# Two layers on eight cores: loads asked for earlier, mean pieces dealt to other units, last attention steps regrouped

## The chip, the cores and the metric

One Trainium2 chip, 8 cores, each running the same program on one of eight sequences (2048 tokens, 2048 features). The metric is the device time in microseconds of the slowest core. The kernel before takes 2622.2 us, median of three runs (2619.76 to 2622.54).

## The reference, cut to what matters

```python
def attn(x):                      # 16 query heads, 4 key/value heads of 128
    q, k, v = x @ Wq.T, x @ Wk.T, x @ Wv.T
    q, k = rotary(q), rotary(k)   # q * cos + rotate_half(q) * sin
    qf, kf = elu(q) + 1, elu(k) + 1
    # causal linear attention, by position s
    state += kf_s outer v_s;  z += kf_s
    out_s = (qf_s @ state) / (qf_s @ z + 1e-6)
    return out @ Wo.T

def quantize(w):
    gamma = mean(abs(w))
    return clip(round(w / (gamma + 1e-8)), -1, 1)

def ffn(x):                       # hidden size 5632
    hidden = sigmoid(x @ quantize(w1).T) * (x @ quantize(w2).T)
    return hidden @ quantize(w3).T

x = x + layernorm(attn(layernorm(x)))
x = x + layernorm(ffn(layernorm(x)))
```

## The kernel before

Tokens go in 16 tiles of 128 rows. The first stage ("x") normalises each x tile on VectorE, transposes it on TensorE and makes V; then 80 feature units ("u") make K and Q in blocks of 128 features by 512 tokens, with the rotation and the elu behind each, and 64 attention steps run 22 units behind them. Seven more steps ("t") finish attention, mixed with the output projection of tile 0; the projection stage ("b") does tiles 1 to 15, with a layernorm, the residual and a second layernorm behind each. Then the feed-forward layer works by 88 strips of w1 and w2 (four units of 16 matmuls each), and last by 16 token tiles against w3. Weights of attention and the halves of w1 and w2 rows whose absolute means are wanted come as "pieces" of 512 KB through one ring of four buffers, in a fixed order: a piece is loaded when the one four before it is used, by ScalarE ("A": a cast, or a sum of absolute values) or VectorE ("D": a sum), at the place in the order that the class Pieces gives it. The first strips of the feed-forward layer are loaded when the last piece is used, and their signs need the threshold made from the mean of w1.

Of the kernel before, what the change touches and what calls it, by code (L numbers as in the profile page):

```python
# [16 lines left out]
S, D, HD = 2048, 2048, 128  # L17
NT = 16
HFF = 5632
NHC = HFF // 128  # L20
NW = HFF * D
EPS_LN, EPS_ATT, EPS_Q = 1e-5, 1e-6, 1e-8
NU = 80
# [28 lines left out]
class Pieces:  # L52
# [3 lines left out]
    def __init__(self):  # L56
        self.rows = []
        self.at = {}
        self.cnt = []
        self.cast = {}  # L60
        tot = {"A": 0, "D": 0}
        gam = iter(range(88 + 2 * NW2A))

        def put(place, eng, kind, idx):
            n = len(self.rows)
            self.rows.append((eng, kind, idx))
            self.at.setdefault(place, []).append(n)
            tot[eng] += 1
            self.cnt.append(dict(tot))
            if kind != "gam":  # L70
                self.cast[(kind, idx)] = tot[eng]

        def gamma(place, engs):
            for e in engs:
                k = next(gam, None)
                if k is not None:
                    put(place, e, "gam", k)

        for c in range(8):
            put(("x", 0), "A", "wv", c)  # L80
        for i in range(1, NT):
            if i >= 12:
                put(("x", i), "A", "wk", 2 * (i - 12))
                put(("x", i), "A", "wk", 2 * (i - 12) + 1)
        for r in range(NU):
            strip = None
            if 13 <= r < 17:
                strip = r - 13
            elif 29 <= r < 33:
                strip = 4 + r - 29  # L90
            elif 45 <= r < 49:
                strip = 8 + r - 45
            elif 56 <= r < 60:
                strip = 12 + r - 56
            if strip is not None:
                put(("u", r), "A", "wq", 2 * strip)
                put(("u", r), "A", "wq", 2 * strip + 1)
                gamma(("u", r), "D")
            elif r < 16:
                gamma(("u", r), "AD"[r % 2] )  # L100
            elif r >= 68:
                put(("u", r), "A", "wo", 2 * (r - 68))
                put(("u", r), "A", "wo", 2 * (r - 68) + 1)
            else:
                gamma(("u", r), "AD")
        for n in range(4):
            put(("t", n), "A", "wo", 24 + 2 * n)
            put(("t", n), "A", "wo", 25 + 2 * n)
        for i in range(NT):
            gamma(("b", i), "ADA" if i % 2 == 0 else "AD")  # L110
        assert next(gam, None) is None

    def of(self, place, eng):
# [40 lines left out]
    _last[unit_bank(*_u)] = _u  # L154
NG2 = NHC - NW2A
G2_AT = {p: [NW2A + 2 * p, NW2A + 2 * p + 1] for p in range(NG2 // 2)}
G3_AT = {p: [k for k in range(3 * (p - 10) // 2, 3 * (p - 9) // 2) if k < NHC] for p in range(10, 40)}
P_G2, P_G3 = 9, 40
Q3_AT = {p: [p - 42] for p in range(42, 42 + NHC)}

# [34 lines left out]
def build_nc():  # L195
# [19 lines left out]
    with ExitStack() as ctx:  # L215
# [95 lines left out]
        r_act, r_dve = sem("ring_act"), sem("ring_dve")  # L311
# [7 lines left out]
        t_o, t_sc, t_st = sem("t_o"), sem("t_sc"), sem("t_st")  # L319
# [131 lines left out]
        @block.gpsimd  # L451
        def _(pool):
            for i in range(NT):
                if 1 <= i < 4:
                    pool.wait_ge(r_act, (4, 6, 7)[i - 1])
                after(pool, a_xn, i - 3)
                pool.dma_start(out=xb[i % 4], in_=x0[128 * i:128 * i + 128, :]).then_inc(x_ld[i % 4], 16)
            pool.wait_ge(t_nd, 64)
            for i in range(2):
                pool.dma_start(out=xr[i], in_=x0[128 * i:128 * i + 128, :]).then_inc(xr_ld[i], 16)  # L460
            for i in range(NT):
                pool.wait_ge(b_x1, i + 1)
                pool.dma_start(out=x1s[128 * i:128 * i + 128, :], in_=ob[i % 2]).then_inc(x1_st[i % 2], 16)
                if i + 2 < NT:
                    pool.dma_start(out=xr[i % 2], in_=x0[128 * (i + 2):128 * (i + 3), :]).then_inc(
                        xr_ld[i % 2], 16)
            for hc in range(NHC):
                pool.wait_ge(c_hid, 4 * hc + 4)
                pool.dma_start(out=hids[:, :, hc, :].rearrange("a p t -> p a t"),
                               in_=hout[hc % 2].rearrange("p (a t) -> p a t", t=256)).then_inc(h_st[hc % 2], 16)  # L470
            for t in range(NT):
                n = D // parts(t)
                for k in range(parts(t)):
                    pool.wait_ge(d_y, ND[t] + k + 1)
                    pool.dma_start(out=y[128 * t:128 * t + 128, n * k:n * k + n],
                                   in_=od[t % 2][:, n * k:n * k + n]).then_inc(y_st[t % 2], 16)
# [3 lines left out]
        def _(pe):  # L480
# [44 lines left out]
            def rot(r):  # L525
                pe.wait_ge(a_cs, r + 1)
                after(pe, a_fin, r)
                pe.matmul(bank(2), ident, qc, start=True, stop=False)  # L528
                pe.matmul(bank(2), perm, qs, start=False, stop=True).then_inc(a_rot, 1)  # L529
# [77 lines left out]
                return pe.matmul(bank(BR[u % 6]), q_all[:, oc, 128 * i:128 * i + 128],  # L607
                                 wo_t[:, oc, 512 * b:512 * b + 512], start=(oc == 0), stop=(oc == 15))

            rot(NU - 1)  # L610
            oc_next = 0
            for n in range(7):
                j = NU + n - LAG
                num_den(j - 1)
                if n < 6:
                    scores(j)
                    state(j)
                if n == 0:
                    pe.wait_ge(a_qb, NU)
                    pe.wait_ge(t_ke, 16)  # L620
                    pe.wait_ge(t_o, 49)
                if n == 1:
                    pe.wait_ge(a_fin, NU)
                    for oc in range(2):
                        wo_mm(0, oc, 2, 2)
                for oc in range(oc_next, oc_next + (4 if n == 6 else 2)):
                    pe.wait_ge(r_act, PC.cast[("wo", 2 * oc + 1)])
                    for b in ([0, 1, 3] if n == 0 else range(4)):
                        mm = wo_mm(0, oc, b, b)
                        if oc == 15:  # L630
                            mm.then_inc(b_u, 1)
                oc_next += 2


            def t2(i, banks):
# [7 lines left out]
            for i in range(1, NT):  # L643
# [3 lines left out]
                for b in range(4):  # L647
                    u = 4 * i + b
# [15 lines left out]
            for s, tb in UNITS:  # L664
                p = POS[s]
# [298 lines left out]
        def _(dve):  # L964
# [24 lines left out]
            def norm1(i):  # L989
                dve.wait_ge(a_rstd, i + 1)  # L990
                after(dve, a_tr, 2 * (i - 1))
                dve.tensor_scalar(xnb[i % 2], xb[i % 4], mv[i % 2][:, 0:1], rstd[i % 2],
                                  OP.subtract, OP.mult).then_inc(a_xn, 1)

            stat1(0)
            for i in range(NT):
                if i + 1 < NT:
                    stat1(i + 1)
                norm1(i)
                use_pieces(("x", i))  # L1000
# [63 lines left out]
            def stat_o(i, b):  # L1064
                dve.wait_ge(b_cp, 4 * i + b + 1)
                bn(ob[i % 2], stats[0], b, b_bn)
# [19 lines left out]
            def threshold(w, bk, n):  # L1086
                dve.wait_ge(g_mm, n)
                dve.tensor_scalar(thr[:, 2 * w:2 * w + 1], bank(bk, 0, 1), 0.5 / NW, 0.5 * EPS_Q,
                                  OP.mult, OP.add)
                dve.tensor_scalar(thr[:, 2 * w + 1:2 * w + 2], bank(bk, 0, 1), -0.5 / NW, -0.5 * EPS_Q,  # L1090
                                  OP.mult, OP.add).then_inc(g_thr, 1)
# [11 lines left out]
                stat_o(0, b)  # L1103
            use_pieces(("b", 0))
            for i in range(1, NT + 1):
                stat_o(i - 1, 3)
                aggr_o(i - 1)
                neg_mean(i - 1)
                x1_tile(i - 1)
                if i < NT:  # L1110
                    stat_o(i, 0)
                    stat_o(i, 1)
                norm2(i - 1)
                if i < NT:
                    stat_o(i, 2)
                    use_pieces(("b", i))
                if i == 12:
                    last = max(n for n in range(NPC) if PC.rows[n][1:] == ("gam", 87))
                    dve.wait_ge(r_act, PC.cnt[last]["A"])
                    dve.wait_ge(r_dve, PC.cnt[last]["D"])  # L1120
                    dve.reduce_sum(gsum[:, 0:1], gcol[:, 0:88], axis=AXL.X).then_inc(g_sum, 1)
                if i == 13:
                    threshold(0, 5, 1)
                if i >= 14:
                    s = i - 14
                    dve.wait_ge(c_sgn, SC.signs[("q", s)])
                    dve.tensor_tensor(qst[s % 3], qst[s % 3], sb, OP.add).then_inc(c_q, 1)
# [119 lines left out]
```

## Time and profile before

| | before |
|---|---|
| time, median of 3 | 2622.2 us |
| the profiled execution's own time | 2619.19 us |
| its span on the slowest core (core 7) | 2617.6 us |
| spans of the eight cores | 2603.5 to 2617.6 us |
| TensorE matmuls busy | 2537.1 us (97%) |
| VectorE busy | 1080.4 us (41%) |
| ScalarE busy | 1159.4 us (44%) |
| mean DMA rate | 173 GB/s |
| chain that ended last, by engine | PE 90%, DMA 3%, DVE 2%, ACT 2% |

PE is TensorE, DVE VectorE, ACT ScalarE, SPq the queue that asks for loads. A wait is idle time of an engine before an instruction, put down to the instruction that released it. L528 is line 528 of the kernel before: the first matmul of a rotation; L1020 is the elu that frees its bank; L557 is the first matmul of an attention step's output; L1127 adds the two sign tiles of a strip; L486 is a transpose; L992 and L1099 are the two normalisations; L693 is the matmul that adds the third sum across partitions.

### The profile page before, as it was taken

What the parts mean: (1) busy time and instruction counts of PE and PEld (TensorE: products, weight loads), DVE (VectorE), ACT (ScalarE), POOL (GpSimd) and SP (SyncE); (2) the same over time, 40 slices, a digit from 0 to 9 for tenths busy, and PEclk for the clock granted to TensorE, in tenths of its full rate; (3) what the DMA queues carried; (4) which work ended last, traced back from release to release, by engine and by line L of the source; (5) the groups of instructions that cost most, each with busy time, mean ns of one, the idle gap of its engine ahead of it and who ended that gap; (6) DMA issues with size and microseconds to landing.
All of it is one profiled execution on the core that took longest, in us unless ns stands there. A gap on an engine that the chain in (4) does not pass through costs nothing.

```text
span 2617.6 us, 33276 instructions; the slowest of 8 cores (2603.5 to 2617.6 us)
## 1 busy us (share of the span) xinstructions
PE 2537.1 (97%) x12182; PEld 1166.1 (45%) x12182; DVE 1080.4 (41%) x1401; ACT 1159.4 (44%) x1319; POOL 74.9 (3%) x115
## 2 busy tenths in 40 slices
PE   5999999999989999999999999999999999999998
PEld 3444444444434444444444444444444444444443
DVE  6458887567654344444423333333331111111111
ACT  4546677755545432233336666666661111111111
POOL 1000000000000000000000000000000000000000
PEclk9999999999989999999999999999999999999999
DMA  7668777576645556455545444444543211222210
GB/s 259 210 197 243 215 246 225 197 230 235 225 160 221 225 182 236 184 208 224 202 159 177 163 172 172 175 173 159 185 161 137 109 53 73 109 109 93 109 65 33
DMA packets 79823, 452.14 MB, mean 173 GB/s; under 512 B 8880, under 2 KB 9008, under 8 KB 43952
## 3 DMA queue, kind: packets, MB, share of 16 engines
q1 hardware_dynamic: 63936, 359.82, 39.9%
q0 software_dynamic: 15728, 90.18, 9.6%
q8 instruction: 101, 1.65, 0.2%
q14 instruction: 58, 0.48, 0.1%
HBM read 393.35 MB, written 56.62 MB: 172 GB/s over the span
## 4 chain that ended last, share of the span: by engine, by line
PE 90%; DMA 3%; DVE 2%; ACT 2%; issue 1%; SPq 0%; ACTq 0%; DVEq 0%; POOLq 0%; POOL 0%
PE psa L697 23%; PE psb L697 22%; PE psb L703 12%; PE psa L703 12%; PE psa L521 9%; PE psa L607 4%; PE psb L607 2%; PE psa L506 2%; DMA arena<-w1s 1%; PE psb L486 1%; DVE arena L979 1%; DMA arena<-x 1%; PE psa L528 1%; ACT arena L757 1%; PE psa L529 1%
## 5 line engine op out<-in xcount | busy, mean ns | idle before, releaser
L697 PE MATMUL psa<-arena 128*128 128x512 bf16 x2880 | 632.5, 380 | 0.0
L697 PE MATMUL psb<-arena 128*128 128x512 bf16 x2752 | 601.5, 379 | 0.0
L697 PEld LDWEIGHTS psa<-arena 128*128 128x128 bf16 x2880 | 282.8, 98 | 342.0 <-issue 4.8
L697 PEld LDWEIGHTS psb<-arena 128*128 128x128 bf16 x2752 | 269.2, 98 | 324.3
L1133 DVE TENSOR_TENSOR arena<-arena 128x2048 bf16<-128x2048 bf16 (+1 forms) x129 | 204.9, 1588 | 424.7 <-ACT arena L877 424.5
L979 DVE BATCH_NORM_STATS2 arena<-arena 128x6 f32<-128x512 f32 x256 | 164.6, 681 | 503.0 <-ACT arena L936 473.4
L874 ACT ACTIVATE arena<-arena 128x2048 bf16<-128x2048 f32 (+1 forms) x132 | 263.3, 1995 | 107.0 <-PE psb L697 49.6
L521 PE MATMUL psa<-arena 128*128 128x512 bf16 x1280 | 308.2, 379 | 0.0
L703 PE MATMUL psa<-arena 128*128 128x512 fp8e4 x1408 | 305.2, 379 | 0.0
L703 PE MATMUL psb<-arena 128*128 128x512 fp8e4 x1408 | 305.2, 379 | 0.0
L906 ACT ACTIVATE arena<-psa 128x512 f32<-128x512 f32 x156 | 92.8, 597 | 470.5 <-DVE arena L1141 264.7
L877 ACT ACTIVATE arena<-arena 128x2048 bf16<-128x2048 f32 x132 | 262.9, 1992 | 0.0
L703 PEld LDWEIGHTS psa<-arena 128*128 128x128 bf16 x1408 | 137.8, 98 | 166.1
L703 PEld LDWEIGHTS psb<-arena 128*128 128x128 bf16 x1408 | 137.8, 98 | 166.1
L1147 DVE TENSOR_REDUCE arena<-arena 128x1 f32<-128x2048 f32 x60 | 136.5, 2283 | 152.3 <-DMA arena<-w3s 100.5
L521 PEld LDWEIGHTS psa<-arena 128*128 128x128 bf16 x1280 | 122.8, 98 | 137.1
L607 PE MATMUL psa<-arena 128*128 128x512 bf16 x688 | 157.4, 383 | 1.3 <-DVE arena L1020 1.3
L1141 DVE TENSOR_TENSOR arena<-psb,arena 128x512 bf16<-128x512 f32 x152 | 100.7, 685 | 121.6 <-PE psb L697 121.6
L936 ACT COPY arena<-psa 128x512 f32<-128x512 f32 x32 | 18.5, 588 | 262.1 <-PE psa L703 262.1
L936 ACT COPY arena<-psb 128x512 f32<-128x512 f32 x32 | 18.8, 587 | 248.1 <-PE psb L703 248.1
L607 PEld LDWEIGHTS psa<-arena 128*128 128x128 bf16 x688 | 67.1, 99 | 79.6 <-issue 4.0
L975 DVE TENSOR_REDUCE arena<-arena 128x1 f32<-128x1024 f32 x76 | 92.0, 1210 | 24.8 <-DMA arena<-w1s 20.0
(104 smaller groups left out, 1615.2 us busy)
## 6 DMA issues: line engine op xcount, KB each, us to landing
arena<-w3s SPq DMA_DIRECT2D x88, 1024.0 KB, 5.0
arena<-w2s SPq DMA_DIRECT2D x60, 1024.0 KB, 7.0
arena<-w1s SPq DMA_DIRECT2D x88, 512.0 KB, 5.2
arena<-w1s SPq DMA_DIRECT2D x44, 1024.0 KB, 5.2
arena<-x POOLq DMA_DIRECT2D x32, 1024.0 KB, 7.1
arena<-w2s SPq DMA_DIRECT2D x56, 512.0 KB, 5.4
hids<-arena POOLq DMA_DIRECT2D x44, 512.0 KB, 6.9
arena<-wqk SPq DMA_DIRECT2D x40, 512.0 KB, 4.8
```

The source lines that it names most:

```text
L521: mm = pe.matmul(bank(r % 2), w[:, 128 * d:128 * d + 128], xn_all[:, tb, d], start=(d == 0), stop=(d == 15))
L607: return pe.matmul(bank(BR[u % 6]), q_all[:, oc, 128 * i:128 * i + 128], wo_t[:, oc, 512 * b:512 * b + 512], start=(oc == 0), stop=(oc == 15))
L697: mm = pe.matmul(bank(unit_bank(s, tb)), qst[p % 3][:, 128 * d:128 * d + 128], q_all[:, d, 512 * tb:512 * tb + 512], start=(d == 0), stop= ...
L703: return pe.matmul(bank(4 * (t % 2) + b), hbuf[(t // 2) % 2][:, hc, 128 * (t % 2):128 * (t % 2) + 128], w3q[:, hc, 512 * b:512 * b + 512], ...
L874: act.activation(dst, src, AF.Sign, bias=thr[:, 2 * w:2 * w + 1], saturate=False if kind == "w" else None)
L877: act.activation(sb, src, AF.Sign, bias=thr[:, 2 * w + 1:2 * w + 2]).then_inc(c_sgn, 1)
L906: act.activation(gate_tile(hc, tb), bank(unit_bank(2 * hc, tb)), AF.Sigmoid).then_inc(c_sig, 1)
L975: dve.reduce_sum(gcol[:, k:k + 1], ring[n % 4], axis=AXL.X, apply_absolute_value=True).then_inc(r_dve, 1)
L979: return dve.bn_stats(st_[:, 6 * b:6 * b + 6], src[:, 512 * b:512 * b + 512]).then_inc(s, 1)
L1133: dve.tensor_tensor(dst, dst, sb, OP.add, saturate=None if row[0] == "q" else False).then_inc(c_q, 1)
L1141: dve.tensor_tensor(hout[hc % 2][:, 512 * tb:512 * tb + 512], bank(unit_bank(2 * hc + 1, tb)), gate_tile(hc, tb), OP.mult).then_inc(c_hid, 1)
L1147: dve.reduce_sum(gcol[:, c:c + 1], cring[SC.slot[n]], axis=AXL.X, apply_absolute_value=True).then_inc(done, 1)
```

## The change

The x tiles 1, 2 and 3 are asked for when 2, 4 and 6 casts of ScalarE are done (before: 4, 6 and 7), and VectorE normalises tile 0 before the statistics of tile 1. Feature units 0 to 12 take two mean pieces each (before: one), the units that cast a strip of Wq none (before: one); projection tiles 0 and 1 take four (before: three and two) and the others three until none is left (before: three and two in turn). The last piece falls in tile 12, where it was in tile 14. The sums of w3 begin at strip 8 (before: 10) and end two strips sooner. The first threshold is made at the head of the loop's turn 14 instead of the end of turn 13. In the last seven attention steps the last rotation moves behind the first three output matmuls, and the 16 contraction steps of tile 0 are dealt 1, 3, 3, 3, 2, 2, 2 (before: 2 each, and 4 at the end).

```diff
@@ -95,9 +95,6 @@
             if strip is not None:
                 put(("u", r), "A", "wq", 2 * strip)
                 put(("u", r), "A", "wq", 2 * strip + 1)
-                gamma(("u", r), "D")
-            elif r < 16:
-                gamma(("u", r), "AD"[r % 2] )
             elif r >= 68:
                 put(("u", r), "A", "wo", 2 * (r - 68))
                 put(("u", r), "A", "wo", 2 * (r - 68) + 1)
@@ -107,7 +104,7 @@
             put(("t", n), "A", "wo", 24 + 2 * n)
             put(("t", n), "A", "wo", 25 + 2 * n)
         for i in range(NT):
-            gamma(("b", i), "ADA" if i % 2 == 0 else "AD")
+            gamma(("b", i), "ADAD" if i < 2 else "ADA")
         assert next(gam, None) is None
 
     def of(self, place, eng):
@@ -154,7 +151,7 @@
     _last[unit_bank(*_u)] = _u
 NG2 = NHC - NW2A
 G2_AT = {p: [NW2A + 2 * p, NW2A + 2 * p + 1] for p in range(NG2 // 2)}
-G3_AT = {p: [k for k in range(3 * (p - 10) // 2, 3 * (p - 9) // 2) if k < NHC] for p in range(10, 40)}
+G3_AT = {p: [k for k in range(3 * (p - 8) // 2, 3 * (p - 7) // 2) if k < NHC] for p in range(8, 40)}
 P_G2, P_G3 = 9, 40
 Q3_AT = {p: [p - 42] for p in range(42, 42 + NHC)}
 
@@ -452,7 +449,7 @@
         def _(pool):
             for i in range(NT):
                 if 1 <= i < 4:
-                    pool.wait_ge(r_act, (4, 6, 7)[i - 1])
+                    pool.wait_ge(r_act, (2, 4, 6)[i - 1])
                 after(pool, a_xn, i - 3)
                 pool.dma_start(out=xb[i % 4], in_=x0[128 * i:128 * i + 128, :]).then_inc(x_ld[i % 4], 16)
             pool.wait_ge(t_nd, 64)
@@ -607,8 +604,9 @@
                 return pe.matmul(bank(BR[u % 6]), q_all[:, oc, 128 * i:128 * i + 128],
                                  wo_t[:, oc, 512 * b:512 * b + 512], start=(oc == 0), stop=(oc == 15))
 
-            rot(NU - 1)
-            oc_next = 0
+
+
+            oc_at = [[0], [1, 2, 3], [4, 5, 6], [7, 8, 9], [10, 11], [12, 13], [14, 15]]
             for n in range(7):
                 j = NU + n - LAG
                 num_den(j - 1)
@@ -618,18 +616,18 @@
                 if n == 0:
                     pe.wait_ge(a_qb, NU)
                     pe.wait_ge(t_ke, 16)
-                    pe.wait_ge(t_o, 49)
-                if n == 1:
+                if n == 2:
                     pe.wait_ge(a_fin, NU)
-                    for oc in range(2):
+                    for oc in range(4):
                         wo_mm(0, oc, 2, 2)
-                for oc in range(oc_next, oc_next + (4 if n == 6 else 2)):
+                for oc in oc_at[n]:
                     pe.wait_ge(r_act, PC.cast[("wo", 2 * oc + 1)])
-                    for b in ([0, 1, 3] if n == 0 else range(4)):
+                    for b in ([0, 1, 3] if n < 2 else range(4)):
                         mm = wo_mm(0, oc, b, b)
                         if oc == 15:
                             mm.then_inc(b_u, 1)
-                oc_next += 2
+                if n == 0:
+                    rot(NU - 1)
 
 
             def t2(i, banks):
@@ -993,7 +991,9 @@
                                   OP.subtract, OP.mult).then_inc(a_xn, 1)
 
             stat1(0)
-            for i in range(NT):
+            norm1(0)
+            stat1(1)
+            for i in range(1, NT):
                 if i + 1 < NT:
                     stat1(i + 1)
                 norm1(i)
@@ -1103,6 +1103,8 @@
                 stat_o(0, b)
             use_pieces(("b", 0))
             for i in range(1, NT + 1):
+                if i == 14:
+                    threshold(0, 5, 1)
                 stat_o(i - 1, 3)
                 aggr_o(i - 1)
                 neg_mean(i - 1)
@@ -1119,8 +1121,6 @@
                     dve.wait_ge(r_act, PC.cnt[last]["A"])
                     dve.wait_ge(r_dve, PC.cnt[last]["D"])
                     dve.reduce_sum(gsum[:, 0:1], gcol[:, 0:88], axis=AXL.X).then_inc(g_sum, 1)
-                if i == 13:
-                    threshold(0, 5, 1)
                 if i >= 14:
                     s = i - 14
                     dve.wait_ge(c_sgn, SC.signs[("q", s)])
```

## Rows read from the trace of the kernel before

**Rows 1.** Waits of TensorE over the span: total us, times, longest.

```profile
PE psb L486 <- DVE arena L992: 35.0, 4, 29.5
PE psb L486 <- DVE arena L1099: 12.2, 2, 10.7
PE psa L528 <- DVE arena L1020: 11.6, 9, 2.8
PE psb L557 <- DVE arena L1037: 2.7, 4, 0.9
PE psb L693 <- DVE arena L1173: 2.7, 1, 2.7
```

**Rows 2.** Windows: length, busy us by engine (instructions), clock, DMA share, GB/s.

```profile
120.00:160.00 40.00, 40.00 (x187) 17.92 (x186) 23.23 (x49) 17.11 (x32) 0.00 (x0) 1.00 0.45 132
160.00:240.00 80.00, 73.95 (x357) 33.44 (x356) 57.11 (x106) 47.25 (x80) 0.00 (x0) 1.00 0.82 237
```

**Rows 3.** Timeline near 757 us: start, busy us, instruction, idle before it and releaser.

```profile
757.61 1.22 DVE L1127 TENSOR_TENSOR arena<-arena 128x2048 bf16<-128x2048 bf16 x1 [11.67 <-ACT arena L877]
```

## The prediction

> TensorE bounds the kernel (97% busy), so only its waits, about 68 us, can be given back [rows 1]. Five of them are touched.
>
> Start: the first wait is 29.5 us because VectorE normalises tile 0 behind the statistics of tile 1. The new order and the earlier x requests let it go first, but tile 1's normalisation still stands behind tile 2's statistics, and the weights share the DMA. I count 3 us of it.
>
> Feature units: the waits of line 528 (11.6 us, 2.8 of them in the tail) gather in 160:240, where TensorE idles 6 us [rows 1, 2]. I read them as ScalarE held by the weight pieces of the strip units, which ask for 1.5 MB each. They now ask for 1 MB, but units 0 to 12 ask for twice as much as before: 18 matmuls each, 187 in 40 us, makes 3.85 us a unit, so 1 MB a unit is about 270 GB/s, against 237 seen in 160:240. I count 3 us.
>
> Tail of attention: the 2.8 us wait and the 2.7 us of line 557 are partly filled by the regrouped output matmuls: 3 us.
>
> Projection: the wait of 10.7 us comes from VectorE standing 11.67 us for the signs of the first strip [rows 1, 3]. Its load waits for the last piece, which moves from tile 14 to tile 12. The signs would then start near 747.5 and end near 751.5 instead of 757.5: 6 us. The two extra pieces in tiles 0 and 1 cost about 1 us. Moving the threshold changes no order.
>
> Third threshold: w3's sums end two strips sooner, so the 2.7 us wait goes.
>
> Sum: 3 + 3 + 3 + 6 - 1 + 2.7, about 17 us: 2605 us, with 2595 to 2615 as the range. Chances: faster 0.92, same 0.05, slower 0.03.
>
> It would end slower if pieces at 237 GB/s stretched thirteen units from 3.85 to 4.4 us (7 us), the denser tiles of the projection stalled TensorE 1.5 us each over twelve (18 us), and so ate the 17: about 2630 us.

## The result, and the profile after

| | before | changed |
|---|---|---|
| time, median | 2621.72 us (4 runs, 2619.76 to 2622.54) | 2597.14 us (4 runs, 2596.47 to 2598.68) |
| the profiled execution's own time | 2619.19 us | 2597.25 us |
| its span on the slowest core | 2617.6 us | 2595.7 us |
| TensorE matmuls busy, same core | 2537.1 us | 2530.1 us |
| waits of TensorE, same core | 68.7 us | 54.0 us |

The ratio is 0.9908, 95% interval 0.9891 to 0.9925: 24.6 us faster. Where a profile below shows the cores of one die at a lower clock, only the cores of the other die are read.

The first and last starts of each stage's matmuls, on all eight cores, say where the time came from (mean, and lowest to highest):

| stage | before | changed | difference of means |
|---|---|---|---|
| start of the first feature unit | 108.9 (106.0 to 111.6) | 108.8 (107.4 to 111.0) | -0.1 |
| feature units, first to last matmul | 388.8 (385.4 to 390.5) | 380.5 (379.9 to 382.2) | -8.4 |
| from there to the first feed-forward matmul | 272.1 (270.3 to 273.8) | 261.4 (261.2 to 262.5) | -10.7 |
| from there to the first matmul against w3 | 1220.8 (1219.5 to 1224.6) | 1222.1 (1219.7 to 1224.7) | +1.2 |

Together 18 us on the mean core. The slowest core, core 7 in both profiles, gained 21.9 us of span: 3.3 at the start, 8.8 in the feature units, 9.6 in the third row and 0.2 in the last.

The waits of TensorE in the changed kernel, same core as [rows 1] (total us, times, longest). L990 and L1099 are the two normalisations, L525 the rotation, L554 the output of an attention step, L685 the matmul of the second threshold:

```profile
PE psb L483 <- DVE arena L990: 35.0, 4, 17.8
PE psb L483 <- DVE arena L1099: 8.5, 5, 4.8
PE psa L685 <- DVE arena L1170: 3.9, 1, 3.9
PE psb L554 <- DVE arena L1037: 2.3, 3, 1.0
PE psa L525 <- DVE arena L1020: 1.9, 3, 0.9
PE psa L604 <- DVE arena L1037: 0.9, 1, 0.9
PE psb L483 <- DVE arena L1090: 0.9, 1, 0.9
```

Against [rows 1]: the rotation's waits fell from 11.6 to 1.9 us, those for the second normalisation from 12.2 to 8.5, those for the first normalisation stayed at 35.0, the wait at the third threshold (2.7) is gone, and one at the second threshold (3.9) is new.

The windows that answer to [rows 2] (length, busy us by engine, granted clock, DMA share, GB/s):

```profile
120.00:160.00 40.00, 39.54 (x184) 17.65 (x183) 28.34 (x50) 22.31 (x42) 0.00 (x0) 1.00 0.97 262
160.00:240.00 80.00, 79.37 (x391) 36.43 (x389) 58.12 (x113) 52.98 (x87) 0.00 (x0) 1.00 0.81 240
```

In 120:160 the DMA moves twice as much as before (262 against 132 GB/s) and TensorE idles 0.46 us of 40; in 160:240 the 6 us of idle time are down to 0.6.

The end of the projection, on the timeline (start, busy us, instruction, idle before it and what ended it):

```profile
701.99 51.71 SPq L412 DMA_DIRECT2D arena<-w1s  x4
...
735.52 1.23 DVE L1127 TENSOR_TENSOR arena<-arena 128x2048 bf16<-128x2048 bf16 x1 [5.79 <-ACT arena L875]
...
750.50 1.87 PE L483 MATMUL psb<-arena 128*128 128x128 bf16 x16 [4.85 <-DVE arena L1099]
```

VectorE's wait for the first strip's signs is 5.79 us where it was 11.67 [rows 3]: the strip is asked for at 701.99, before the signs are due, and only ScalarE's two sign passes of 2 us are left in it. TensorE's wait behind it is 4.85 us.

### The profile page after: what moved, and what is told of

Same layout as the page of the kernel before. It is cut to its first block, busy times and chain, and to the rows that moved or that the text cites. A ratio compares the mean times of both kernels' runs of the same rounds, so it can differ in the third digit from the quotient of the medians.

```text
span 2595.7 us, 33284 instructions; the slowest of 8 cores (2588.2 to 2595.7 us)
## 1 busy us (share of the span) xinstructions
PE 2530.1 (97%) x12182; PEld 1164.4 (45%) x12182; DVE 1072.6 (41%) x1392; ACT 1167.2 (45%) x1337; POOL 74.9 (3%) x115
## 4 chain that ended last, share of the span: by engine, by line
PE 90%; DVE 3%; DMA 3%; ACT 2%; issue 1%; SPq 0%; ACTq 0%; DVEq 0%; POOLq 0%; POOL 0%
PE psa L695 23%; PE psb L695 23%; PE psb L701 12%; PE psa L701 12%; PE psa L518 9%; PE psa L604 3%; PE psb L604 2%; PE psa L503 2%; DVE arena L977 1%; DMA arena<-wv 1%; DMA arena<-w1s 1%; PE psb L483 1%; DVE arena L1078 1%; PE psa L525 1%; PE psa L526 1%
## 5 line engine op out<-in xcount | busy, mean ns | idle before, releaser
L977 DVE BATCH_NORM_STATS2 arena<-arena 128x6 f32<-128x512 f32 x256 | 164.6, 681 | 498.7 <-ACT arena L934 473.4
L755 ACT CAST arena<-arena 128x1024 bf16<-128x1024 f32 x80 | 79.8, 1039 | 22.5 <-DMA arena<-wv 19.7
```

Of the source, the lines that this page charges most:

```text
L755: act.copy(dst, src).then_inc(r_act, 1)
L977: return dve.bn_stats(st_[:, 6 * b:6 * b + 6], src[:, 512 * b:512 * b + 512]).then_inc(s, 1)
```

## What held the feature units before

Three views of the kernel before, on the stretch with the most idle time. First VectorE's timeline:

```profile
167.74 0.69 DVE L1020 SCALAR_TENSOR_TENSOR arena<-psa,arena 128x512 bf16<-128x512 f32 x1
172.41 1.22 DVE L975 TENSOR_REDUCE arena<-arena 128x1 f32<-128x1024 f32 x1 [3.98 <-DMA arena<-w1s]
173.55 0.41 DVE L1009 TENSOR_TENSOR arena<-arena 128x512 bf16<-128x512 bf16 x1
...
174.61 0.69 DVE L1020 SCALAR_TENSOR_TENSOR arena<-psa,arena 128x512 bf16<-128x512 f32 x1
```

and TensorE's, for the rotation that this elu (L1020) releases:

```profile
175.45 0.38 PE L528 MATMUL psa<-arena 128*128 128x512 bf16 x1 [2.77 <-DVE arena L1020]
```

and ScalarE's, for the copy (L795) that those products also need:

```profile
170.08 0.59 ACT L795 CAST arena<-psa 128x512 bf16<-128x512 f32 x1
```

VectorE stood 3.98 us for its own mean piece (L975), and everything behind it in its order, the next rotation's products (L1009) and the elu, came late. ScalarE stood for pieces too (5.6 us for weights in 100:240, 2.6 at the longest), but at each of the four waits of a rotation from 175 to 191 us its copy was done before VectorE had summed its piece, so VectorE was the last to release them. Three explanations were open: the bytes of the third piece, the 1.2 us of VectorE's sum, and the piece's turn in the ring.

## The experiments

All are compared with the kernel before, run beside them on the same chip.

**The dealing of the pieces alone.**

```diff
-                gamma(("u", r), "D")
-            elif r < 16:
-                gamma(("u", r), "AD"[r % 2] )
...
-            gamma(("b", i), "ADA" if i % 2 == 0 else "AD")
+            gamma(("b", i), "ADAD" if i < 2 else "ADA")
```

> The kernel before with the new dealing of the pieces and nothing else of the change. Theory: the pieces carry most of the measured 24.6 us, because VectorE no longer stands for its own piece in the strip units (four stretches of units) and because the load of the first feed-forward strip is asked for two tiles sooner. The feature units, from their first to their last matmul, should take about 380 us as in the changed kernel (before: 385.4 to 390.5 by core), TensorE's longest wait for the second normalisation should fall from 10.7 to about 4.8 us, and the whole should take about 2606 us. The seven attention steps should not change. Rival: the gain is the sum of many small ones, the start and the attention steps among them; then this kernel stays above 2613 us.

Measured: ratio 0.9936 (0.9916 to 0.9956), 16.8 us faster (11.6 to 22.1). Feature units 380.6 to 383.0 us on cores 0 to 3, and 265.3 to 266.1 us from there to the first feed-forward matmul. The waits of TensorE on core 3:

```profile
PE psb L483 <- DVE arena L1096: 8.0, 4, 4.9
PE psa L525 <- DVE arena L1017: 5.3, 5, 2.8
PE psb L554 <- DVE arena L1034: 2.3, 4, 0.7
PE psb L690 <- DVE arena L1170: 2.3, 1, 2.3
```

By the medians the pieces carry two thirds of the 24.6 us. The rotation's 2.8 us wait that is left is the one in the tail of attention, which this kernel leaves as it was.

**The third piece's bytes taken away.** The 16 pieces stay in VectorE's order and in the ring, but load an eighth of their columns.

```diff
+SMALL = {n for place, ns in PC.at.items() if place[0] == "u" for n in ns
+         if PC.rows[n][1] == "gam" and any(PC.rows[m][1] == "wq" for m in ns)}
...
-                sp.dma_start(out=ring[n % 4], in_=src).then_inc(r_ld[n % 4], 16)
+                m = 128 if n in SMALL else 1024
+                sp.dma_start(out=ring[n % 4][:, 0:m], in_=src[:, 0:m]).then_inc(r_ld[n % 4], 16)
```

> The kernel before; the 16 mean pieces of VectorE in the units that also cast a strip of Wq bring in 128 of their 1024 columns (64 KB, not 512), while VectorE sums the whole buffer, so its output differs by the means of w1. Theory A, the bytes: three pieces a unit are more than the DMA lands in one, so VectorE stands for its piece ahead of the next rotation. Without the bytes the units should fall from 385 to 390 us to about 380, the waits of the rotation's matmul from 11.6 us to about 3 (those of the tail), and the time by 6 to 10 us, to about 2613. Theory B, the work: the 1.2 us sum in VectorE's order delays the elu. Then nothing changes: 2620 to 2622 us.

Measured: ratio 0.997 (0.9956 to 0.9984), 7.9 us faster; the units took 383.1 to 387.0 us (mean 385.4), not 380. The rotations that waited, from TensorE's timeline on core 7:

```profile
171.60 0.38 PE L531 MATMUL psa<-arena 128*128 128x512 bf16 x1 [0.61 <-DVE arena L1023]
...
182.66 0.38 PE L531 MATMUL psa<-arena 128*128 128x512 bf16 x1 [2.96 <-DVE arena L1023]
...
498.77 0.38 PE L531 MATMUL psa<-arena 128*128 128x512 bf16 x1 [2.81 <-DVE arena L1023]
```

The waits behind the later strips are gone, but a whole one of 2.96 us stays behind the first strips. The bytes are a part, not all of it. But the short loads were not free: they landed 3.3 us after they were asked for (median on core 0), against 5.2 us for the whole pieces of w1 in the same run.

**The third piece's work taken away.** The 16 pieces load whole, VectorE sums an eighth (SMALL is the same set as above).

```diff
-                    dve.reduce_sum(gcol[:, k:k + 1], ring[n % 4], axis=AXL.X,
+                    dve.reduce_sum(gcol[:, k:k + 1], ring[n % 4][:, 0:128 if n in SMALL else 1024], axis=AXL.X,
```

> The kernel before; the same 16 pieces are loaded whole, but VectorE sums 128 of their 1024 columns, so its output differs by the means of w1. Theory A (bytes): VectorE still stands for the load, so the units keep their 385 to 390 us and the time stays within 2 us of the kernel before. Theory B (the work of the sum): the units fall by 6 to 10 us to about 380, and the time to about 2613 us.

Measured: ratio 0.9986 (0.9971 to 1.0001); the units took 388.7 to 395.9 us on cores 4 to 7. VectorE's waits in 100:240 on core 4:

```profile
DVE arena L977 <- DMA arena<-w1s: 15.2, 5, 5.2
```

VectorE still stands for its pieces (9.1 us in the same stretch on the same core of the kernel before, and 9.1 to 13.9 over its cores), and nothing got shorter. The 1.2 us of the sum are not the cause.

**The third piece taken away altogether.**

```diff
-                gamma(("u", r), "D")
+                next(gam)
...
-                    last = max(n for n in range(NPC) if PC.rows[n][1:] == ("gam", 87))
+                    last = max(n for n in range(NPC) if PC.rows[n][1] == "gam" and PC.rows[n][2] <= 87)
```

The second edit lets the sum over w1's pieces wait for the last one that is left.

> The kernel before with the 16 mean pieces of the units that cast a strip of Wq left out altogether (neither loaded nor summed, so its output differs by the means of w1); every other piece stays in its place. With the same pieces' loads cut to 128 columns a wait of 2.8 to 3.0 us stayed near 182 us, behind the first strips, while those of the later strips went. Theory C, ring turns: a third piece in a unit takes one of four buffers, whatever its bytes, so the ring reaches less than two units ahead; without the piece the units should fall to about 380 us, the wait near 182 us should go, and the time should fall by about 9 us, to 2612. Theory D, the step from one piece a unit (units 0 to 12) to two: the wait near 182 us stays at 2 to 3 us, the units keep 383 to 387 us, and the time falls by 6 to 8 us only.

Measured: ratio 0.9951 (0.9936 to 0.9966), 12.8 us faster (8.9 to 16.8). The units took 380.1 to 381.6 us (mean 380.5, as in the changed kernel). On core 2, all of VectorE's waits in 100:240, where none is for a piece (on the other cores they come to 0 to 3.7 us; L1009 waits for ScalarE's copy of a unit, L1025 for an attention step's scores), and then two of TensorE's over the span:

```profile
DVE arena L1009 <- ACT arena L795: 50.4, 30, 12.6
DVE arena L1025 <- PE psa L535: 2.6, 8, 0.3
```

```profile
PE psb L486 <- DVE arena L1099: 16.0, 3, 13.8
PE psa L528 <- DVE arena L1020: 2.8, 1, 2.8
```

Of the first matmul of a rotation (L528) one wait is left, that of the tail; on two other cores there is one more, of 0.2 and 0.8 us, and on a third the rotation's second matmul waited 1.5 us. The wait near 182 us went with the pieces although units 0 to 12 still take one piece each and the later units two: the step from one piece a unit to two is not what held the first strips. What remained with an eighth of the bytes was the piece's turn in the ring of four, with the 3.3 us that the short load still took to land; no run separates these two. ScalarE's waits for pieces went as well (10.1 us in 100:240 of the kernel before on core 7, 0.7 here), so it is the trace, not this run, that names VectorE as the last to release the rotations. The time fell by a little more than the units did; the 9 us expected lie at the edge of the interval. The second normalisation's wait (13.8 us at the longest) did not shrink, so the two effects are separate.

**Three pieces in every projection tile.** Nothing ahead of the projection differs from the kernel before.

```diff
-            gamma(("b", i), "ADA" if i % 2 == 0 else "AD")
+            gamma(("b", i), "ADA")
```

> The kernel before with three mean pieces in every projection tile (before: three and two in turn), so the last piece falls in tile 12 and not in tile 14; the feature units are as before. Theory: VectorE's wait of 11.67 us for the first strip's signs is the wait for a load that is asked for only after the last piece, and falls to about 6 us; TensorE's wait of 10.7 us falls to about 4.8 us, and the time by about 6 us, to 2615 or 2616 us. Rival: the denser tiles make VectorE and ScalarE late for the second normalisations and give the gain back, or the wait is not set by the load; then the time stays within 2 us of the kernel before.

Measured: ratio 0.9983 (0.996 to 1.0006), which settles nothing. The stage does: 262.9 to 264.1 us on cores 4 to 7 from the last unit to the first feed-forward matmul, against 270.3 to 273.8 before, 8.7 us less by the means. The waits on core 4:

```profile
PE psa L528 <- DVE arena L1020: 14.0, 9, 3.6
PE psb L486 <- DVE arena L1099: 6.2, 3, 4.5
PE psb L486 <- DVE arena L1090: 0.7, 1, 0.7
```

The wait of 10.7 to 12.2 us is 4.5, and that before the first threshold's end fell from 2.0 to 0.7. The units, with the same instructions as before, took 392.3 to 396.2 us here: while three pieces fall in one unit, their length differs from run to run, and that hides the gain in the time.

**The changed kernel with the sums of w3 as before.**

```diff
-G3_AT = {p: [k for k in range(3 * (p - 8) // 2, 3 * (p - 7) // 2) if k < NHC] for p in range(8, 40)}
+G3_AT = {p: [k for k in range(3 * (p - 10) // 2, 3 * (p - 9) // 2) if k < NHC] for p in range(10, 40)}
```

> The changed kernel with the sums of w3 begun at strip 10 again, as before. Theory: in the changed kernel the sum of w3's first strip stands in VectorE's order ahead of the second threshold's sum and waits for its load, which costs TensorE up to 3.9 us at the second threshold and takes back what the third threshold no longer waits (2.7 us). With the sums back, the wait at the second threshold goes, one of 1 to 4 us at the third returns, the stage from the first feed-forward matmul to the first one against w3 stays within 1219 to 1225 us, and the time stays within 2 us of the changed kernel's 2597. Rival: the earlier sums are a gain of their own, 2.7 us and the slower clock behind it; then this kernel takes 2601 us or more.

Measured: ratio 0.99 (0.9869 to 0.9931), the same as the changed kernel's 0.9908. The wait at the second threshold (0.8 to 4.2 us by core in the changed kernel) is gone, and the one at the third is back: 0.3 to 8.1 us by core, 3.1 on the mean core, where the kernel before has 0.6 to 2.7. The longest, on core 3:

```profile
PE psb L691 <- DVE arena L1173: 8.1, 1, 8.1
```

The stage took 1219.1 to 1228.8 us, beyond the 1225 that were expected. So moving the sums paid one wait with another: by this comparison neither a gain nor a loss shows in the time. The timeline of the changed kernel (core 7) shows the wait that it bought:

```profile
887.63 2.29 DVE L1147 TENSOR_REDUCE arena<-arena 128x1 f32<-128x2048 f32 x1 [8.49 <-DMA arena<-w3s]
889.84 0.23 DVE L1170 TENSOR_REDUCE arena<-arena 128x1 f32<-128x88 f32 x1
...
890.22 0.35 PE L685 MATMUL psa<-arena 128*128 128x1 f32 x2 [3.91 <-DVE arena L1170]
...
890.43 8.75 PE L695 MATMUL psb<-arena 128*128 128x512 bf16 x32
```

VectorE waits 8.49 us for w3's first strip, and only then takes the sum (L1170) that the second threshold needs. The 32 matmuls behind it took 8.75 us, where 32 took 7.07 elsewhere.

## Why the prediction was right, and which of its terms were off

The time, 2597.14 us, lies in the range given (2595 to 2615), but near its low end: the forecast was a gain of 17 us, and 24.6 were measured. That it lies in the range is in part luck, for the misses went both ways: for the feature units, the projection, the tail of attention, the start and the third threshold the stages give 8.4, 6.3, 4.4, 0.1 and -1.2 us, where 3, 5, 3, 3 and 2.7 were forecast. The main cause of the gain is the new dealing of the mean pieces. Put alone into the kernel before, it made it 16.8 us faster (ratio 0.9936, 0.9916 to 0.9956). It does two things: the feature units lose 6.7 us there (382.2 us on the mean of four cores, against 388.8; 8.4 in the whole change), because the units that cast a strip of Wq no longer hold a third piece, and the projection loses about 6 us, because the first feed-forward strip is asked for earlier.

**Feature units: forecast 3 us, measured 8.4.** This is the step that failed, in size and in mechanism. The prediction had the rotations wait for ScalarE, held by the weight pieces. ScalarE did stand for them, 5.6 us between 100 and 240 us, but in the trace of the kernel before VectorE releases the rotations last: it stood for its own mean piece, 3.98 us at the worst, with the next rotation's products and elu behind it in its order. With the 16 pieces of the strip units taken out, the units took 380.5 us on the mean core instead of 388.8, and the kernel was 12.8 us faster. With an eighth of their bytes it was 7.9 us faster, and a wait of 2.96 us stayed; with an eighth of their sums nothing changed. So the cost was the third piece in a unit, in part by its bytes and for the rest by its turn in the ring of four buffers and the 3.3 us that even the short load takes to land, which no run separates; it was not VectorE's work. Nor is it VectorE's standing as such: in the changed kernel VectorE stood 15.4 us for its pieces in the same stretch, more than the 12.8 before, but 8.0 us of that came ahead of its first sum, and no stand behind that was longer than 2.1 us (core 7). The fear that took 6 us off this term, that two pieces a unit in units 0 to 12, about 270 GB/s, were more than the core gets, was wrong: it got 262 GB/s from 120 to 160 us, with the DMA busy 0.97 of the time, and TensorE idled 0.46 us there (0 to 1.3 us over the eight cores). (The Trainium skill, HBM Reference, section Specifications (TRN2), gives about 358 GB/s for a core when both of its domain stream. The changed kernel comes to that for ten microseconds, 356 GB/s from 80 us on core 5; in the feature units it stays below, with 274 to 283 GB/s on core 7 in the ten-microsecond windows from 150 to 180 us, at a DMA share of 0.94 to 1.01.)

**Projection: forecast 5 us net, measured 6.3.** Right. With the pieces dealt anew and nothing else, the stretch from the last unit to the first feed-forward matmul took 265.8 us (mean of four cores) instead of 272.1. TensorE's wait for the second normalisation fell from 10.7 to 4.85 us, the 6 us that were computed from the last piece's place and ScalarE's two sign passes. The extra pieces in tiles 0 and 1 cost about 2.5 us and not 1: with three pieces in every tile, which also puts one piece less into tile 12, the same stretch took 263.4 us. Unforeseen was 1.1 us at the first threshold (a wait of 2.0 us became 0.9).

**Tail of attention: forecast 3 us, measured 4.4.** The same stretch is 261.4 us in the changed kernel and 265.8 with the pieces alone; of the parts by which the two differ, the regrouped last steps and the moved threshold lie in it, and the wait at the threshold is 0.9 us in both. The regrouping was not run by itself.

**Start: forecast 3 us, measured 0.1.** The forecast had VectorE normalise tile 0 ahead of tile 1's statistics and named what would still hold tile 1, the statistics of tile 2 and the shared DMA, and still counted 3 us. On the slowest core TensorE's first transposes came at 17.81 us instead of 29.53, but the matmuls of V began at 35.64 us instead of 35.02: the second wait grew by as much as the first had shrunk. Over the eight cores V began 1.1 us sooner on the mean, and the first feature unit 0.1 us. The rows of the changed kernel, on the timeline (L977 is the statistics of tiles 1 and 2, L755 the last cast of Wv, L483 the transposes of tile 1):

```profile
23.62 2.47 DVE L977 BATCH_NORM_STATS2 arena<-arena 128x6 f32<-128x512 f32 x4 [6.07 <-DMA arena<-x]
...
28.62 2.47 DVE L977 BATCH_NORM_STATS2 arena<-arena 128x6 f32<-128x512 f32 x4 [2.16 <-DMA arena<-x]
30.85 1.04 ACT L755 CAST arena<-arena 128x1024 bf16<-128x1024 f32 x1 [3.82 <-DMA arena<-wv]
...
33.98 1.87 PE L483 MATMUL psb<-arena 128*128 128x128 bf16 x16 [14.31 <-DVE arena L990]
```

and those of the kernel before that answer to the last two:

```profile
21.94 1.05 ACT L757 CAST arena<-arena 128x1024 bf16<-128x1024 f32 x1 [1.06 <-DMA arena<-wv]
...
33.36 1.86 PE L486 MATMUL psb<-arena 128*128 128x128 bf16 x16 [1.96 <-DVE arena L992]
```

The last cast of Wv slipped from 21.94 to 30.85 us, and ScalarE makes tile 1's scale only behind it. The core moved 267 GB/s in the first 40 us, 269 before: x and Wv share the core's DMA, and what x got sooner Wv got later. This is read from the two timelines; the start was not run by itself. (The Trainium skill, Trainium Kernel Development and Optimization, section Key Constraints, says that transfers asked for from different engines run on the same 16 DMA engines; this trace agrees, 267 against 269 GB/s.)

**Third threshold: forecast 2.7 us, measured nothing.** Ending the sums of w3 two strips sooner was to take away TensorE's wait of 2.7 us. It is gone, but the sum of w3's first strip now stands in VectorE's order ahead of the second threshold's sum, and TensorE waits 3.9 us there (0.8 to 4.2 by core). The stage got 1.2 us longer on the mean core. The prediction looked at the strip where the sums end and not at the one where they begin. With the sums of the changed kernel put back to begin at strip 10, the ratio to the kernel before was 0.99 (0.9869 to 0.9931), against 0.9908 for the whole change.

**The way to a slower kernel**, thirteen units stretched to 4.4 us by the DMA and twelve projection tiles with 1.5 us of waits each, did not come: the units were not stretched, and on core 7 the denser tiles cost TensorE 0.4 and 1.25 us early on, where tiles take four pieces, and 0.2 to 0.3 us twice after that.

What stays open: the stage differences add up to 18 us on the mean core, and to 21.9 us on the slowest core of the profiled executions; the 24.6 us between the medians have an interval of 19.7 to 28.6, and the runs do not say how the rest is shared. Of core 7's 21.9 us, 3.3 lie before the first feature unit, where the kernel before lost 2.9 us to a lower clock behind a wait at 86.79 us (below).

## What to carry to other kernels

Where several engines take from one ring in a fixed order, count the pieces per stage against the ring's depth and the rate at which they land, and look for the engine that stands for its own piece with critical work behind it: here, taking 16 side jobs out of the tightest units was worth 8 us of their stage, though each was only 1.2 us of VectorE's time. A load that is asked for only after the last piece is set by that piece's place, so dealing the pieces moves two stages at once. When work is moved earlier, check what it now stands in front of at its new place, and when one transfer is asked for earlier, which other one pays.

## What the runs showed of the hardware

- In 120:160 of the changed kernel, where all eight cores load, each got 248 to 271 GB/s at a DMA share of 0.90 to 0.97; that was enough for 1 MB per feature unit of 3.85 us with hardly a wait. The share alone does not give the rate: ten microseconds at a share of 1.02 moved 277 GB/s (from 150 us, core 1), and ten at 1.00 moved 356 (from 80 us, core 5).
- Two waits of TensorE of nearly the same length ended differently. In the kernel before, on core 7 (timeline):

```profile
86.79 1.87 PE L486 MATMUL psb<-arena 128*128 128x128 bf16 x16 [2.99 <-DVE arena L992]
88.45 5.71 PE L506 MATMUL psa<-arena 128*128 128x512 bf16 x16
```

and in the changed one:

```profile
86.33 1.05 PE L483 MATMUL psb<-arena 128*128 128x128 bf16 x16 [2.44 <-DVE arena L990]
87.22 3.62 PE L503 MATMUL psa<-arena 128*128 128x512 bf16 x16
```

After the wait of 2.99 us the granted clock was 0.50 (1.2 GHz) for the next 5 us, and the next 32 matmuls took 2.9 us more; after the one of 2.44 us it stayed at 1.00 (2.4 GHz). So a wait can cost as much again in the matmuls behind it. Its length alone did not decide: before the last rotation all eight cores of the kernel before waited the same 2.81 us, and over the next 5 us six of them had a clock of 0.66 to 0.72 and two 1.00. On core 7, 7.0 of the 21.9 us of span are shorter matmul time and 14.7 are waits.
- The length of the feature units with three pieces in the strip units was not a constant: 385 to 391 us in one profile, and 392 to 396 on cores 4 to 7 of another kernel that has the same instructions there. Without the third piece it was 379.8 to 383.0 in four kernels.
